# A four-layer kernel with routed experts: expert lists in two batches of eight sequences, eight tile buffers, and layers run two groups at a time

### What is the reference?

```python
def _L0(x, domain_id, ...):          # adapter by domain, residual, layer norm      (groups of 4 sequences)
def _L1(x, mask, timestep, bias, ...):
    ...
    x = x + (ctx @ Wo + bo)                       # 16-head attention with a bias
    h = _ln(x) * g2 + beta2
    ff = _gelu2(h @ W1 + b1) @ W2 + b2
    return x + ff
def _L2(x, expert_idx, Wi, bi, Wo, bo, gamma, beta):      # one expert for each sequence
    h = gelu(einsum('bsh,bhi->bsi', x, Wi[expert_idx]) + bi[expert_idx])
    o = einsum('bsi,bih->bsh', h, Wo[expert_idx]) + bo[expert_idx]
    return layernorm(o + x) * gamma[expert_idx] + beta[expert_idx]
def _L3(x, subject_ids, ...):
    h = layernorm(x, 1e-05) * ln_g + ln_b
    m_t, v_t = h.mean(1, keepdims=True), h.var(1, keepdims=True)
    h = (h - m_t) * rsqrt(v_t + 1e-08) * gamma[:, None, :] + beta[:, None, :]
    h_flat = h.reshape(-1, D)
    gates, idx = top_k(softmax(h_flat @ router_w), 2)
    gates = gates / gates.sum(-1, keepdims=True)
    combine = zeros((N, E)).at[arange(N)[:, None], idx].add(gates)
    hid = relu(einsum('nd,edf->nef', h_flat, exp_w1) + exp_b1)
    eout = einsum('nef,efd->ned', hid, exp_w2) + exp_b2
    return x + einsum('ned,ne->nd', eout, combine).reshape(x.shape)
```

### What was edited?

- Attention normalizes three of the four groups for the feed-forward part within its own loop (before sequences 6, 10 and 14 and behind them).
- The layers of groups 0 and 1 are interleaved, then those of groups 2 and 3. Several buffers and PSUM banks that were two become four.
- The routed lists are made in two batches, each of eight sequences: `list_counts`, `list_tiles` and `next_batch` in place of one `list_tiles`. Each batch has 23 tiles, 46 in all, where there were 39. The second batch's rows of each expert begin at the next multiple of 128 behind the first's.
- The routing of groups 0 and 1 lies among the layers of groups 2 and 3; the routing of groups 2 and 3 lies between tiles of the first batch, at fixed tile numbers, on every engine.
- Tile buffers for weights and rows are eight; result buffers stay four. SyncE sends for a tile's weights ahead of its rows.
- Two norms of layer 3 move from VectorE to ScalarE (`norm_l3`, `token_norm`); VectorE works out their shifts (`shift_l3`, `shift_token`).

```diff
@@ -28,18 +28,22 @@
 HB = 2
 MASKS = 24
 C_VECTORS = 14
-CAP = B * S
-NT = (2 * B * S + E3 * 127) // 128
-NTP = 40
+CAP = B * S + 128
+NBATCH = 2
+NT = (2 * B * S // NBATCH + E3 * 127) // 128
+NTILES = NBATCH * NT
+NTP = NTILES
 XW = D + 1
-XROWS = E3 * CAP + 256
+XROWS = E3 * CAP + 512
 TRASH = NTP * 128
-NZ = 13
-NW = 4
+X2_AT = (6, 10, 14)
+NZ = 12
+NW = 8
+NY = 4
 PACK = FF + FC + D
 N_ROUTE = 128 + 64 + NTP + 2 * B + 1
-NORMS = (("x", 0), ("x", 1), ("x", 2), ("n", 0), ("x", 3), ("l", 0), ("n", 1), ("t", 0),
-         ("l", 1), ("n", 2), ("t", 1), ("l", 2), ("n", 3), ("t", 2), ("l", 3), ("t", 3))
+NORMS = (("x", 0), ("x", 1), ("x", 2), ("x", 3), ("n", 0), ("l", 0), ("n", 1), ("l", 1), ("t", 0), ("t", 1),
+         ("n", 2), ("l", 2), ("n", 3), ("l", 3), ("t", 2), ("t", 3))
...
-    smalls = [late, k_late[:, 4096:8192]]
-    hf, x3T, x3, r3, xs3, hl, hfs = ([smalls[p][:, a:a + 512].rearrange("p (b d) -> p b d", b=GB) for p in range(2)]
-                                     for a in range(0, 3584, 512))
-    h2T = [smalls[p][:, 3584:4096].rearrange("p (c t) -> p c t", c=FC) for p in range(2)]
+    hf, xs3, hl, hfs = ([late[:, a + 512 * p:a + 512 * p + 512].rearrange("p (b d) -> p b d", b=GB) for p in range(2)]
+                        for a in range(0, 4096, 1024))
     ff1T = [k_late[:, 2048 * p:2048 * p + 2048].rearrange("p (c t) -> p c t", c=FC) for p in range(2)]
-    hrow = [area[:, 0:2 * GB * XW].rearrange("p (k b c) -> p k b c", k=2, b=GB) for area in (v_late, q_late)]
+    x3, x3T = ([k_late[:, a + 512 * n:a + 512 * n + 512].rearrange("p (b d) -> p b d", b=GB) for n in range(NG)]
+               for a in (4096, 6144))
+    r3 = [q_late[:, 512 * n:512 * n + 512].rearrange("p (b d) -> p b d", b=GB) for n in range(NG)]
+    h2T = [v_late[:, 512 * j:512 * j + 512].rearrange("p (c t) -> p c t", c=FC) for j in range(GB)]
+    hrow = [area[:, 0:2 * GB * XW].rearrange("p (k b c) -> p k b c", k=2, b=GB)
+            for area in (y_late, biasx[:, 3, :, :].rearrange("p a b -> p (a b)"))]
     w2slot = [[b_late[j // 2][:, j % 2 * 1024:j % 2 * 1024 + 1024] for j in range(GB)],
               [biasx[:, j // 2, j % 2 * 8:j % 2 * 8 + 8, :].rearrange("p a b -> p (a b)") for j in range(GB)]]
     rows2 = [tail[:, :, :, :], biasx[:, 2, 0:12, :].rearrange("p (b r) d -> p b r d", b=GB)]
     zeros = tail[:, :, :, :].rearrange("p b r d -> p (b r d)")[:, 0:XROWS // 128 * XW // NZ]
     packs = [k_late[:, PACK * i:PACK * i + PACK] for i in range(NW)]
-    xt = [k_late[:, NW * PACK + XW * i:NW * PACK + XW * i + XW] for i in range(NW)]
-    xtT = [k_late[:, NW * (PACK + XW) + D * i:NW * (PACK + XW) + D * i + D] for i in range(2)]
-    y_out = [k_late[:, NW * (PACK + XW) + D * (2 + i):NW * (PACK + XW) + D * (3 + i)] for i in range(NW)]
-    assert NW * (PACK + XW) + D * (2 + NW) <= 4096
-    hid = [biasx[:, 3, 4 * i:4 * i + 4, :] for i in range(2)]
+    tile_area = k_late[:, 6144:8192]
+    xt = [tile_area[:, XW * i:XW * i + XW] for i in range(NW)]
+    xtT = [q_late[:, D * i:D * i + D] for i in range(2)]
+    y_out = [tile_area[:, NW * XW + D * i:NW * XW + D * i + D] for i in range(NY)]
+    assert NW * PACK <= 6144 and NW * XW + NY * D <= 2048
+    hid = [v_late[:, 512 * i:512 * i + 512].rearrange("p (c t) -> p c t", c=FC) for i in range(2)]
     y_back = [late[:, 1024 * g:1024 * g + 1024].rearrange("p (k b d) -> p k b d", k=2, b=GB) for g in range(NG)]
-    table = late[0:1, 0:1536]
+    table = b_late[0][0:1, 0:1792]
 
...
             e = sp.value_load(expert_i[:, t:t + 1], min_val=0, max_val=E3 - 1)
+            sp.dma_start(packs[i], dram["exp_pack"][e]).then_inc(pack_loaded[i], 16)
             r = sp.value_load(row_i[:, t:t + 1], min_val=0, max_val=E3 * CAP)
+            if t == 0:
+                sp.wait_ge(wo2_psum, GB * NG)
+                sp.wait_ge(scattered[0], 16 * 2 * GB)
+                sp.wait_ge(scattered[1], 16 * 2 * GB)
+            if t == NT:
+                sp.wait_ge(scattered[2], 16 * 2 * GB)
+                sp.wait_ge(scattered[3], 16 * 2 * GB)
             sp.dma_start(xt[i], x_rows[bass.ds(r, 128), :]).then_inc(xt_loaded[i], 16)
-            sp.dma_start(packs[i], dram["exp_pack"][e]).then_inc(pack_loaded[i], 16)
-
+
+        sp.wait_ge(x3T_ready, NG)
+        sp.wait_ge(x3b_ready, NG)
         sp.wait_ge(table_ready, 1)
-        for n in range(NG):
-            sp.wait_ge(scattered[n], 16 * 2 * GB)
-        for t in range(NT):
+        for t in range(NTILES):
+            if t == NT:
+                sp.wait_ge(table_ready, 2)
             load_tile(t)
 
...
-        turn_x2(0)
+        turn_x2(0, (hf_ready, 0))
         ff_hidden(0)
+        turn_x2(1, (hf_ready, 1))
+        ff_hidden(1)
         ff_out(0)
-        turn_x2(1)
-        ff_hidden(1)
-        turn_x3(0)
         ff_out(1)
-        layer2(0)
-        turn_x2(2)
+        turn_x3(0, (hf_ready, 2))
+        l2_hidden(0, 0)
+        l2_hidden(0, 1)
+        turn_x3(1, (x3T_ready, 1))
+        l2_hidden(0, 2)
+        l2_out(0, 0)
+        l2_hidden(0, 3)
+        l2_out(0, 1)
+        l2_hidden(1, 0)
+        l2_out(0, 2)
+        turn_x2(2, (x3T_ready, 2))
+        l2_hidden(1, 1)
+        l2_out(0, 3)
+        l2_hidden(1, 2)
+        l2_out(1, 0)
+        turn_x2(3, (hf_ready, 3))
+        l2_hidden(1, 3)
+        l2_out(1, 1)
+        l2_out(1, 2)
+        l2_out(1, 3)
         ff_hidden(2)
-        turn_x3(1)
-        turn_x4(0)
+        turn_x4(0, (hf_ready, 4))
+        ff_hidden(3)
         ff_out(2)
-        layer2(1)
         router(0)
-        turn_x2(3)
-        ff_hidden(3)
-        turn_x3(2)
+        turn_back(0, (e_hl, 1))
+        turn_x4(1, (e_row, 1))
+        ff_out(3)
         ranks(0)
-        turn_x4(1)
-        ff_out(3)
-        layer2(2)
+        turn_x3(2, (e_hl, 2))
+        l2_hidden(2, 0)
         router(1)
-        turn_x3(3)
+        turn_back(1, (x3T_ready, 3))
+        l2_hidden(2, 1)
+        turn_x3(3, (e_row, 2))
+        l2_hidden(2, 2)
+        l2_out(2, 0)
         ranks(1)
-        turn_x4(2)
-        layer2(3)
-        router(2)
-        ranks(2)
-        turn_x4(3)
-        router(3)
-        ranks(3)
+        l2_hidden(2, 3)
+        l2_out(2, 1)
+        l2_hidden(3, 0)
+        l2_out(2, 2)
+        l2_hidden(3, 1)
+        l2_out(2, 3)
+        l2_hidden(3, 2)
+        l2_out(3, 0)
+        l2_hidden(3, 3)
+        l2_out(3, 1)
+        l2_out(3, 2)
+        l2_out(3, 3)
 
...
-        for t in range(NT):
-            if t + 2 < NT:
+        for t in range(NTILES):
+            if t == 2:
+                turn_x4(2, (r3_sum, 4))
+            if t == 4:
+                turn_x4(3, (e_hl, 3))
+            if t == 6:
+                router(2)
+                turn_back(2, (e_hl, 4))
+            if t == 9:
+                ranks(2)
+            if t == 11:
+                router(3)
+                turn_back(3, (e_row, 3))
+            if t == 14:
+                ranks(3)
+            if t == NT - 2:
+                pe.wait_ge(table_ready, 2)
+            if t + 2 < NTILES:
                 turn_tile(t + 2)
-            if t + 1 < NT:
+            if t + 1 < NTILES:
                 tile_hidden(t + 1)
             tile_out(t)
 
...
+        norm_l3(2)
+        act.wait_ge(r3_sum, NG)
+        act.wait_ge(x4_ready, NG)
         tile_turned(0)
         tile_turned(1)
-        for t in range(NT):
-            if t + 2 < NT:
+        for t in range(NTILES):
+            if t == 1:
+                norm_l3(3)
+            if t == 2:
+                x4_turned(2)
+            if t == 4:
+                x4_turned(3)
+            if t == 5:
+                token_norm(2)
+            if t == 6:
+                rows_turned(2)
+            if t == 8:
+                gate_tanh(2)
+            if t == 9:
+                token_norm(3)
+            if t == 11:
+                rows_turned(3)
+            if t == 13:
+                gate_tanh(3)
+            if t + 2 < NTILES:
                 tile_turned(t + 2)
             tile_relu(t)
 
...
         for t in range(B):
+            if t in X2_AT:
+                spread_x2(X2_AT.index(t))
             attend(t)
+            if t in X2_AT:
+                norm_x2(X2_AT.index(t))
         divide(B - 2)
-        spread_x2(0)
         finish(B - 2)
-        norm_x2(0)
         divide(B - 1)
         finish(B - 1)
...
-        def list_tiles():
+        def list_counts(batch):
 
             step = nch.step
-            step(v.scalar_tensor_tensor(out=count, in0=iota8[0:1, :], scalar=-float(CAP), in1=first_slot[0:1, :],
-                                        op0=ALU.mult, op1=ALU.add))
+            step(v.tensor_tensor(count, first_slot[0:1, :], began[0:1, :], ALU.subtract))
             step(v.tensor_scalar(count_i, count, 127.0, None, ALU.add))
             step(v.tensor_scalar(tiles_i, count_i, 7, None, ALU.logical_shift_right))
             step(v.tensor_scalar(rows_e, tiles_i, 128.0, None, ALU.mult))
```

(274 more changed lines are left out.)

54 lines of the change are left out of this document (27 added, 27 removed).

### What does the profiler show before the change?

How to read it: one execution, slowest core, us unless ns; L and a number is a source line. 1 busy time by engine, 2 the same in 40 slices (tenths; PEclk the granted TensorE clock), 3 DMA queues, 4 the chain that set the end, 5 groups by cost and what they waited for, 6 DMA issues and landing times.

```text
span 542.2 us, 8997 instructions
## 1 busy us (share of the span) xinstructions
PE 375.4 (69%) x2731; PEld 280.0 (52%) x2731; DVE 247.9 (46%) x1314; ACT 187.8 (35%) x494; POOL 191.3 (35%) x166
## 2 busy tenths in 40 slices
PE   2994355999999999789484939354077766767740
PEld 2681243556666566458283838344076655656640
DVE  3589985457877786520717063655001111111116
ACT  1515232233445444445342513111033333434420
POOL 4013434355666560231302025277412222223320
PEclk9956778589999999899895985855569999999985
DMA  7997000124234650600244201011245455545527
GB/s 242 424 407 304 1 1 1 51 107 154 93 146 157 272 177 1 214 1 1 63 151 124 90 0 40 1 39 44 64 124 144 131 147 141 145 131 145 149 75 212
DMA packets 32096, 66.58 MB, mean 123 GB/s; under 512 B 3889, under 2 KB 19505, under 8 KB 29874
## 3 DMA queue, kind: packets, MB, share of 16 engines
q1 hardware_dynamic: 29778, 61.34, 34.9%
q0 software_dynamic: 2272, 4.67, 2.4%
HBM read 51.69 MB, written 14.30 MB: 122 GB/s over the span
## 4 chain that ended last, share of the span: by engine, by line
PE 49%; DVE 19%; DMA 10%; ACT 8%; issue 6%; SPq 4%; POOL 3%; DVEq 0%; POOLq 0%; ACTq 0%
PE ps L400 36%; DMA k_late<-x_rows 7%; PE ps L536 6%; ACT biasx L981 4%; DVE xn L1015 3%; POOL x_rows L1496 2%; ACT p_area L868 2%; SPq L373 2%; SPq L374 2%; DVE st L1186 2%; DVE k_masked L1108 1%; PE ps L744 1%; DMA p_area<-in_adapters 1%; PE ps L563 1%; DVE st L1007 1%
## 5 line engine op out<-in xcount | busy, mean ns | idle before, releaser
L1533 POOL DMA_INDIRECT y_home<-k_late,target x39 | 37.3, 957 | 100.6 <-DVE target L1384 99.9
L1390 DVE TENSOR_TENSOR k_late<-ps,k_late 128x128 f32<-128x128 f32 x39 | 11.4, 291 | 117.6 <-PE ps L400 117.6
L868 ACT ACTIVATE p_area<-ps 128x512 f32<-128x512 f32 x64 | 38.2, 597 | 68.5 <-PE ps L400 68.5
L400 PE MATMUL ps<-w_area,biasx 128*128 x312 | 45.8, 291 | 21.1 <-ACT biasx L981 21.1
L400 PEld LDWEIGHTS ps<-w_area,biasx 128*128 128x128 f32 x312 | 38.6, 194 | 28.0 <-issue 27.9
L1445 POOL TENSOR_TENSOR biasx<-biasx,mneg 128x2048 f32<-128x2048 f32 x12 | 49.1, 4095 | 9.9 <-ACT mneg L818 9.6
L1139 DVE CUSTOM_DVE_ANT_0 biasx<-ps,biasx 128x128 f32<-128x128 f32 x192 | 42.2, 285 | 7.2 <-PE ps L400 7.2
L974 ACT ACTIVATE k_late<-ps 128x128 f32<-128x128 f32 x39 | 10.8, 277 | 98.9 <-PE ps L744 98.9
L981 ACT ACTIVATE biasx<-ps,k_late 128x128 f32<-128x128 f32 x156 | 44.2, 374 | 1.3 <-PE ps L400 1.2
L400 PE MATMUL ps<-k_late 128*128 128x128 f32 x312 | 43.8, 286 | 0.0
L400 PEld LDWEIGHTS ps<-k_late 128*128 128x128 f32 x312 | 40.2, 202 | 0.0
(11 more groups left out here) (243 smaller groups left out, 750.7 us busy)
## 6 DMA issues: line engine op xcount, KB each, us to landing
k_late<-in_exp_pack SPq DMA_DIRECT2D x39, 322.0 KB, 3.3
biasx<-in_attn_bias SPq DMA_DIRECT2D x12, 1024.0 KB, 4.9
x_rows<-tail SPq DMA_DIRECT2D x13, 645.0 KB, 18.6
bias<-in_attn_bias SPq DMA_DIRECT2D x4, 1024.0 KB, 12.0
b_late<-in_l_w SPq DMA_DIRECT2D x8, 512.0 KB, 4.7
biasx<-in_l_w SPq DMA_DIRECT2D x8, 512.0 KB, 5.8
k_late<-x_rows SPq DMA_DIRECT2D x39, 64.5 KB, 1.9
w_area<-in_exp_w SPq DMA_DIRECT2D x1, 2048.0 KB, 10.4
```

Source lines behind the costliest of these rows:

```text
L400: return pe.matmul(o, l, r, start=start, stop=stop, **kw)
L868: act.activation(pT[q % 2], bank4(2 + q % 2), ACT.Exp).then_inc(exp_ready, 1)
L1390: v.tensor_tensor(y_out[t % NW], bank4((2, 5)[t % 2])[:, 0, :], packs[t % NW][:, FF + FC:PACK], ALU.add).then_inc(t_y, 1)
L1533: pool.indirect_dma_start(y_home, bass.IndirectOffsetOnAxis(ap=target[:, t:t + 1], axis=0), y_out[t % NW], None).then_inc(y_sent[t % NW], 16)
```

### What were the times without the change?

| | before |
|---|---|
| median of three runs | 546.5 us |
| the profiled execution, its own time | 544.03 us |
| its span | 542.2 us |
| TensorE (PE) busy | 375.4 us, 69% |
| VectorE (DVE) busy | 247.9 us, 46% |
| ScalarE (ACT) busy | 187.8 us, 35% |
| GpSimd (POOL) busy | 191.3 us, 35% |
| mean granted TensorE clock | 0.84 |

### What was expected?

The prediction saw layers, routing tail and expert tiles in series, the tail the main prize; -46 + 14 - 14 + 13 = -33, some 5 us back: -28, 546.5 to 518, 3 off for high-set terms: 515 us, range 495 to 535.

### Did it help?

New time over old: 0.909, so faster.

| | before | after |
|---|---|---|
| median, four runs each | 544.69 us | 495.61 us (494.37 to 496.27) |
| ratio, 95% interval | | 0.909 (0.904 to 0.915) |
| span of the profiled execution | 542.2 us | 494.4 us |
| last product of the layers ends | 343.7 us | 320.4 us |
| first tile's result is added on VectorE | 401.2 us | 337.2 us |

The account below looks back on a forecast made before the run.

Parts of the forecast that it names:

- The routing between the last layer and the first tile goes: Routing tail of 53.4 us between layers and tiles: 7 us left for last sum, norm, first row load; 46 us gone.
- Layers: In the layers, two groups in streams fill part of TensorE's 29 idle us: 14 us saved, ending near 330.
- Tiles: Expert tile stage: 46 tiles instead of 39 at 2.98 us each, 137 us, 13 more than before.
- What eight buffers remove: In the tiles, every second tile's wait for rows, whose load begins once the last result frees the buffer, goes away.
- Inserts, the second half's routing between tiles: Between tiles: four turned groups, two routers, two rank sums and ScalarE's norms come back as 14 us.
- GpSimd, with two scatters and a store in a tile, "lags but catches up": In the tile stage, GpSimd's indirect store takes 0.957 us; with two scatters in a tile it lags but catches up.
- allowance of 5 us for stalls: Some 5 us back for stalls at fixed insertion slots and for norms put among attention's VectorE work.
- Norms within attention cost time: Norms put among attention's VectorE work cost a share of some 5 us, which also covers stalls at insertion slots.
- The way to a slower kernel that the forecast gave: Whole kernel: fourteen insertions stall 3 us each, tiles stay 3.19 us, streams win nothing: about 562 us; slower 0.03.

### Why was the prediction right in direction and 20 us too slow?

The forecast was 515 us, range 495 to 535; 495.6 us were measured, only 0.6 us inside the range's lower edge. Main cause of the 49 us: the tiles' first result comes 64 us earlier, because the routing of the second half of the sequences no longer stands ahead of the first tile and because the layers of two groups, interleaved, leave TensorE 14.3 us idle instead of 30.9, most of which it had waited for the norms of layer 3; and eight tile buffers let 46 tiles, with routing in between, last only 16 us longer than 39 did. Each part was taken back alone from the changed kernel (495.6 us): layers one group after another 521.8 us, routing of the second half ahead of the tiles 508.8 us, four tile buffers 546.3 us. These prices don't add up to the gain, as the parts depend on each other: the buffers are worth 21 to 22 us alone in the kernel before (523.7 us), and 51 us in the changed one, but only 18.5 us there once a tile's rows are again sent for ahead of its weights (514.1 us).

Step by step:

- **The routing between the last layer and the first tile goes: forecast -46 us, measured about -41.** From the last product of the layers to the first tile's result were 57.5 us, and are 16.8. The step was right. A little of it stays because GpSimd issues sixteen scatters of the first batch ahead of the power (the reciprocal root) that a norm needs: it issues the last scatter at 320.2 us, and VectorE had waited 4.4 us for that power when it went on at 322.3.
- **Layers: forecast -14 us, measured -22.4.** The term was mis-sized. The forecast took half of TensorE's idle time without asking what it waited for; the trace before shows it. Three waits of TensorE for the norms of layer 3, 8.7, 7.7 and 7.2 us, make 23.6 us, and interleaving puts another group's work there. Not all of it is saved: TensorE idles 16.6 us less, as 8.0 us of new waits stand behind the same norms by way of ScalarE, which works them ahead of the feed-forward's Gelu. The other 5.8 us are TensorE's busy time, at a granted clock of 0.89 instead of 0.82, for which the forecast had no term. With the layers put back one after another, norms on ScalarE and all else kept, TensorE waited 22.6 us for the norms of layer 3 again, was busy 10 us more in the layers at a clock of 0.79, and the first tile came 27 us later.
- **Tiles: forecast 2.98 us each, measured 2.75.** This is the step that failed. It took the period from one tile of the trace before, from turn (428.12 us) to the end of the product (431.10). But that tile's turn stood alone behind a wait for its rows. In steady order the next turn begins before the product ends (at 430.92 us there), so a period must be read from product to product. The same trace had it. The timeline of the kernel before, one tile on:

```profile
429.93 1.15 PE L400 MATMUL ps<-w_area,biasx 128*128 x8 [0.58 <-ACT biasx L981]
...
432.68 1.15 PE L400 MATMUL ps<-w_area,biasx 128*128 x8 [0.59 <-ACT biasx L981]
```

  2.75 us apart. Seven more tiles cost 7 x 2.75 = 19 us, and the 39 others got 19 us shorter, as in the kernel before with eight buffers alone (102.6 instead of 121.7 us). Forecast +13 us for the tiles, measured 0.
- **What eight buffers remove** was named rightly: a loop over two tiles, from a result read out, through SyncE and the rows' load, to the turn. What the forecast didn't see is that the change also sends for 322 KB of weights ahead of the rows. With four buffers that order costs 32 us (546.3 against 514.1 us with the rows first): the rows then land in a median of 2.7 us instead of 1.9, the weights' issue stands in the loop too, and TensorE works at a granted clock of 0.89 instead of 0.97. With eight no tile waits for its rows within a batch.
- **Inserts, the second half's routing between tiles: forecast +14 us, measured 10.8.** The term was nearly right; 0.7 us of it is one product at a granted clock of 0.56 (1.87 us instead of 1.15). With this routing ahead of the tiles the tile stage lost all of it and the start came 30.7 us later, and the kernel 13 us slower.
- **GpSimd, with two scatters and a store in a tile, "lags but catches up": wrong, +5.8 us.** It catches up only behind the batch boundary. The forecast's allowance of 5 us for stalls covers the amount, by luck, as it was set aside for other causes. Eight tiles hold one store and two scatters each: 3 x 1.26 = 3.8 us of GpSimd against 2.75 us of TensorE, so it falls 1 us behind with each and ends the last scatter at 404 us, for which the batch boundary waits. The forecast set 0.957 us for one store and left out the 0.30 us between two. With half of these scatters left out the boundary gap was 2.75 us and the kernel took 490.3 us. The Trainium skill, in Perfetto Trace Analysis, DMA Instruction — SWDGE (GPSIMD), says that the profiler's window of such an instruction ends when the descriptors are written and not when the data has moved; the trace agrees, with 0.96 us for the instruction and 2.28 us from its start until the last scatter had landed. By the fixed 2.0 us and bytes / 436e3 us of the Trainium skill's DMA: Bandwidth & Descriptors, Anatomy of one DMA — SWDGE (gpsimd) path, 64.5 KB would be 2.15 us, an estimate close to that.
- **Norms within attention cost time: wrong.** The first feed-forward product starts at 227.7 us, 228.6 before, though VectorE is busy 128.7 us of the 167.7 us ahead of it (from 60 us on) instead of 120.3 of 168.6. Whether these norms, or those moved to ScalarE, gain anything by themselves stays open, as neither was taken back alone.

By the traces, then: -0.9 - 22.4 - 40.7 + 0 + 10.8 + 5.8 = -47.4 us of the 47.8 between the two spans, against a forecast of -31.

The way to a slower kernel that the forecast gave, 562 us with some fourteen insertions of 3 us each and tiles of 3.19 us, didn't come: inserted routing lengthened six gaps, by 1 to 2.5 us each, since TensorE waited for none of the routing's inputs there.

### What carries over to other kernels?

Read the period of a pipeline from product to product in a stretch that waits for nothing, not along one tile that has just waited. When a list must be complete before its use, split it so that the first half's consumers run beside the second half's making; then count the queue that makes it (here 1.26 us for each indirect DMA), because the consumers' own stores share it. When buffers are few, send for what the loop waits on first: the order of two DMA issues cost 32 us with four buffers.

### What did the runs show of the hardware that was not expected?

Indirect DMAs issued back to back by GpSimd take 1.26 us each: 0.96 us and 0.30 us of issue between. And the granted clock can fall right behind dense work. The windows of the trace after, two neighbouring ones:

```profile
364.00:366.50 2.50, 2.15 (x19) 1.95 (x18) 0.00 (x0) 1.21 (x5) 0.96 (x1) 1.00 0.52 133
366.50:370.30 3.80, 3.56 (x17) 3.50 (x18) 1.21 (x7) 1.40 (x6) 0.61 (x1) 0.56 0.16 54
```

TensorE was busy 86% of the first, then had 0.56 of its clock, near the lower of its two levels (1.2 and 2.4 GHz), for some 3.8 us. The product in it took 1.87 us instead of 1.15. What makes the clock fall there wasn't settled; it stretches two neighbouring gaps, one of the six with inserts and the one behind it.
